# A windowed top-32 attention kernel: scores made two groups ahead, transposed weights in two buffers

## The edit

- TensorE makes the scores two groups ahead of the group VectorE works on (one before), ScalarE's copies of the scores stay one group ahead, and GpSimd expands the queries three groups ahead (two before).
- `WT` gets a second buffer. ScalarE's copy of the transposed weights stands behind the next group's Ln and two Exps (ahead of them before).
- `denominator` and `inverse_norm` go from the second section of a body to the third, behind the copy of the scores; `context` goes from the first to the second on TensorE; the later steps move to other sections, `query_norm` and `residual_t` of TensorE to the next body. `LAG` is 3, so the loop runs one body more.
- The norms move from bank 6 to bank 5, which the context has too; some setup pieces change banks and places (the Hebbian matrix goes from before the loop into its first body).

```diff
...
         W = sb("W", [P, SLOTS, P])
-        WT = sb("WT", [P, SLOTS, NS, QB, NH])
+        WT = sb("WT", [P, 2, SLOTS, NS, QB, NH])
         V = sb("V", [P, NS, 2, P])
...
         pD = bank[5][:, TOK:2 * TOK]
-        pN = bank[6][:, 0:TOK]
-        pH = bank[6][:, TOK:2 * TOK]
+        pN = bank[5][:, 0:TOK]
+        pH = bank[5][:, TOK:2 * TOK]
         pX = bank[7][:, 0:TOK]
...
         pM = [bank[2][:, 16:20], bank[1][:, 320:324]]
-        pT1 = [bank[0][:, :], bank[1][:, :], bank[0][:, :], bank[1][:, :]] + 4 * [bank[5][:, :]]
+        pT1 = [bank[0][:, :], bank[1][:, :], bank[0][:, :], bank[1][:, :]] + 4 * [bank[6][:, :]]
         pQ1 = [bank[6][:, :], bank[7][:, :], bank[6][:, :], bank[7][:, :]] + 4 * [bank[7][:, :]]
-        pmod = [bank[2][:, 0:4].rearrange("p (j b) -> p j b", b=B), bank[4][:, 2 * D:2 * D + 4].rearrange("p (j b) -> p j b", b=B)]
-        pF = bank[6][:, 0:D]
-        pH0 = bank[6][:, D:D + HD]
+        pmod = [bank[2][:, 0:4].rearrange("p (j b) -> p j b", b=B), bank[2][:, 8:12].rearrange("p (j b) -> p j b", b=B)]
+        pF = bank[5][:, 0:D]
+        pH0 = bank[5][:, D:D + HD]
...
-        LAG = 2
+        LAG = 3
...
-            def expand(i, u):
-
-                n = NU * i + u
+            def expand(n):
+
+                i, u = n // NU, n % NU
                 if known(n, GROUPS):
...
-            def ahead(i, u):
-
-                if u + 2 < NU:
-                    expand(i, u + 2)
-                else:
-                    expand(i + 1, u + 2 - NU)
-
             def body(i):
...
                 distance(n, 0)
-                ahead(i, 0)
+                expand(n + 3)
                 if i == 0:
+                    heb_matrix()
                     normed1(UNITS + 1)
-                gate(i - 1)
-                weigh(n, 0)
-                distance(n + 1, 1)
-                hebbian(i - 1)
-                ahead(i, 1)
-                if i == 0:
-                    normed1(UNITS + 2)
                 if i == 1:
...
                     pads(1)
-                refined(i - 1)
-                weigh(n + 1, 1)
-                scaled(i - 1)
-                distance(n + 2, 2)
-                gated(i - 1)
-                ahead(i, 2)
+
+                weigh(n, 0)
+                distance(n + 1, 1)
+                expand(n + 4)
+                gate(i - 1)
                 if i == 0:
-                    normed1(UNITS + 3)
-                weigh(n + 2, 2)
-                distance(n + 3, 3)
-                ahead(i, 3)
-                if i == 0:
-                    decoder_parts()
+                    normed1(UNITS + 2)
                 if i == 1:
...
                     squares(UNITS + 3)
+
+                weigh(n + 1, 1)
+                distance(n + 2, 2)
+                expand(n + 5)
+                hebbian(i - 1)
+                if i == 0:
+                    normed1(UNITS + 3)
+                refined(i - 1)
+
+                weigh(n + 2, 2)
+                distance(n + 3, 3)
+                scaled(i - 1)
+                expand(n + 6)
+                gated(i - 1)
+                if i == 0:
+                    decoder_parts()
...
                     need(act, wt_ready, n + 1)
-                    need(act, context_ready, i)
-                    a.activation(WT[:, u * GB:(u + 1) * GB].rearrange("p k s t h -> p k (s t h)"), pW[u % 2],
+                    need(act, context_ready, i - 1)
+                    a.activation(WT[:, i % 2, u * GB:(u + 1) * GB].rearrange("p k s t h -> p k (s t h)"), pW[u % 2],
                                  ACT.Copy).then_inc(wt_copied, 1)
...
                 scores(n + 1, 1)
-                if i == 2:
-                    a.preload_act_table_set(GELU)
-                    hidden(1)
-                weights_t(n - 1, 3, i - 1)
+                result(i - 3)
                 ln_distance(n, 0)
-                residual_t(i - 2)
                 distance(n, 0)
                 decay(n, 0)
+                weights_t(n - 1, 3, i - 1)
+                query_norm(i - 1)
                 if i == 0:
...
                 left_out(n, 0)
-                inverse_norm(i - 1)
-                denominator(i - 1)
                 scores(n + 2, 2)
+                residual_t(i - 2)
+                ln_distance(n + 1, 1)
+                distance(n + 1, 1)
+                decay(n + 1, 1)
+                weights_t(n, 0, i)
                 if i == 0:
...
                     modulated(UNITS + 1)
-                weights_t(n, 0, i)
-                ln_distance(n + 1, 1)
-                rstd(i - 2)
-                distance(n + 1, 1)
-                decay(n + 1, 1)
                 left_out(n + 1, 1)
-                normed_ff(i - 2)
                 scores(n + 3, 3)
-                if i == 0:
-                    queries(UNITS + 1)
-                    modulated(UNITS + 2)
                 if i == 2:
+                    a.preload_act_table_set(GELU)
+                    hidden(1)
+                if i == 3:
                     act.wait_ge(metric_product, 2)
...
                     softplus(1)
+                inverse_norm(i - 1)
+                denominator(i - 1)
+                ln_distance(n + 2, 2)
+                distance(n + 2, 2)
+                decay(n + 2, 2)
+                weights_t(n + 1, 1, i)
+                values(i)
+                if i == 0:
+                    queries(UNITS + 1)
+                    modulated(UNITS + 2)
                 if i == 1:
                     ffn_matrices()
-                weights_t(n + 1, 1, i)
-                ln_distance(n + 2, 2)
-                values(i)
-                distance(n + 2, 2)
-                decay(n + 2, 2)
                 left_out(n + 2, 2)
-                result(i - 2)
                 scores(n + 4, 0)
+                rstd(i - 2)
+                ln_distance(n + 3, 3)
+                distance(n + 3, 3)
+                decay(n + 3, 3)
+                normed_ff(i - 2)
+                weights_t(n + 2, 2, i)
                 if i == 0:
...
                     modulated(UNITS + 3)
-                weights_t(n + 2, 2, i)
-                ln_distance(n + 3, 3)
-                query_norm(i)
-                distance(n + 3, 3)
-                decay(n + 3, 3)
...
                     take8(1, 0)
-                if i == 3:
+                if i == 4:
                     metric(1)
...
                     dve.wait_ge(mod_product, 2)
-                    dve.wait_ge(spectrum_ready, 1)
                     modulation(1)
...
-            def scores(i, u):
-
-                n = NU * i + u
+            def scores(n):
+
+                i, u = n // NU, n % NU
                 if known(n, GROUPS):
...
             query_product(2)
+            modulation(1)
             query_product(3)
...
             hebbian()
-            modulation(1)
             gate_rows()
             pe.wait_ge(q2_ready, 1)
-            scores(0, 0)
+            scores(0)
+            scores(1)
             spectrum()
...
                     need(pe, wt_copied, NU * i + NU)
-                    need(pe, den_ready, i)
-                    need(pe, rden_ready, i)
-                    need(pe, context_copied, i)
+                    need(pe, qh_copied, i + 1)
                     ones = co("parity").rearrange("p (e c) -> p e c", e=2)
...
                         for h in range(4):
-                            own = WT[:, :, :, :, 2 * h + e]
+                            own = WT[:, i % 2, :, :, :, 2 * h + e]
                             taken = bass.AP(tensor=own.tensor, offset=own.offset,
...
                                                 V[:, s, e, h * PQ:(h + 1) * PQ],
-                                                WT[:, :, s, :, 2 * h + e], start=(e == 0), stop=(e == 1))
+                                                WT[:, i % 2, :, s, :, 2 * h + e], start=(e == 0), stop=(e == 1))
                     last.then_inc(context_ready, 1)
...
                 if known(k, SUPERS):
-                    need(pe, closed_ready, k)
-                    need(pe, qh_copied, k)
+                    need(pe, context_copied, k)
                     t.matmul(pN.rearrange("p (s t) -> p s t", s=NS), co("same_head"), streams(Q2, column(k), SQ),
...
                     need(pe, x1t_copied, k + 1)
-                    need(pe, lnq_ready, min(k + 2, SUPERS))
-                    need(pe, closed_ready, min(k + 2, SUPERS))
-                    need(pe, qh_copied, min(k + 2, SUPERS))
+                    need(pe, zr_ready, k)
                     for c in range(2):
...
                 n = NU * i
-                if i == 2:
-                    hidden(1)
-                if i == 3:
-                    pe.wait_ge(softplus_ready, 2)
-                scores(i, 1)
+                scores(n + 2)
                 if i == 0:
...
                     query_product(UNITS + 3)
-                    pe.wait_ge(h_ready, 2 * UNITS)
                 weights_t(n - 1, 3)
-                context(i - 1)
-                centred(i - 2)
```

(66 more changed lines are left out.)

## What the kernel has to compute

```python
dist = jnp.sqrt((diff * diff * m_h).sum(axis=-1) + 1e-08)
neg_d, loc = jax.lax.top_k(-dist, K)                  # K = 32 of WINDOW = 64
infl = jnp.exp(-topd)
infl = infl / (infl.sum(axis=-1, keepdims=True) + 1e-08)
context = jnp.einsum('btk,btkd->btd', infl, neighbor_v)
context = context + gate * 0.1 * heb_ctx
outs.append(q_h * context)
...
x = x + ga * attention(h)
h = _layernorm(x, axis=-1) * (1 + cb) + sb
x = x + gb * filter(h)
```

## Baseline

| what | before |
|---|---|
| time, median of 3 runs | 416.86 us (416.65 to 417.96) |
| the profiled execution: time, span | 414.25 us, 412.5 us |
| VectorE (DVE) busy | 361.6 us, 88% |
| TensorE (PE) busy | 307.4 us, 75% |
| ScalarE (ACT) busy | 271.5 us, 66% |
| GpSimd (POOL) busy | 261.1 us, 63% |
| mean granted clock of TensorE | 0.924 |

### Profiler output for the unedited kernel

The page is one execution under the profiler, slowest core; times in us unless marked ns, Lnnn a source line. Parts: engine busy times, 40 slices in busy tenths (PEclk is TensorE's granted clock), DMA queues, the critical chain, the costliest instruction groups (busy, mean ns, idle before and its releaser), DMA issues.

```text
span 412.5 us, 14549 instructions
## 1 busy us (share of the span) xinstructions
PE 307.4 (75%) x4798; PEld 210.6 (51%) x4798; DVE 361.6 (88%) x3193; ACT 271.5 (66%) x761; POOL 261.1 (63%) x354
## 2 busy tenths in 40 slices
PE   2894977696968777786868697777868686968565
PEld 1472545464645545454635565554546364645443
DVE  5699969979998989989898989899898989898811
ACT  2764667877776757677676667576767766775733
POOL 3376488776667676665666666765666666667420
PEclk9987789899998989898999989898989999898979
DMA  8100000000000000000000000000000000000000
GB/s 291 67 2 2 1 4 1 2 3 16 2 14 2 15 3 15 3 2 14 2 16 2 14 5 15 2 15 2 2 15 3 15 2 15 2 15 4 14 2 25
DMA packets 4395, 6.71 MB, mean 16 GB/s; under 512 B 480, under 2 KB 2784, under 8 KB 4320
## 3 DMA queue, kind: packets, MB, share of 16 engines
q1 hardware_dynamic: 3456, 4.20, 3.0%
q10 hardware_dynamic: 864, 1.59, 1.0%
HBM read 3.68 MB, written 2.10 MB: 14 GB/s over the span
## 4 chain that ended last, share of the span: by engine, by line
PE 44%; ACT 22%; issue 18%; POOL 9%; DVE 6%; DMA 1%; POOLq 0%
PE bank L1124 10%; POOL W L413 8%; PE bank L1140 8%; PE bank L1145 7%; ACT WT L647 5%; PE bank L1185 4%; PE bank L1116 3%; ACT Y L641 3%; ACT V L657 3%; ACT Y L628 2%; ACT Y L622 2%; PE bank L1080 2%; PE bank L1087 2%; PE bank L1154 2%; PE bank L1156 2%
## 5 line engine op out<-in xcount | busy, mean ns | idle before, releaser
L923 DVE MATCH_REPLACE8 R<-top,R 128x67 f32<-128x67 f32 x768 | 154.7, 214 | 0.0
L413 POOL TENSOR_TENSOR W<-Y,U 128x268 f32<-128x268 f32 x64 | 48.2, 754 | 112.7 <-ACT Y L641 101.3
L920 DVE MAX8 top<-R 128x8 f32<-128x67 f32 x768 | 117.2, 215 | 0.0
L1124 PE MATMUL bank<-CO,W 128*128 128x128 f32 x256 | 43.9, 296 | 73.9 <-POOL W L413 71.7
L647 ACT ACTIVATE WT<-bank 128x512 f32<-128x512 f32 x64 | 38.2, 597 | 54.1 <-PE bank L1124 53.9
L1124 PEld LDWEIGHTS bank<-CO,W 128*128 128x128 f32 x256 | 28.0, 145 | 85.1 <-POOL W L413 77.3
L395 POOL TENSOR_TENSOR A<-Q,HM 128x512 f32<-128x512 f32 x63 | 67.8, 1075 | 1.9 <-DVE MH L850 1.9
L923 DVE MATCH_VALUE_LOAD R<-top,R 128x8 f32 x768 | 61.2, 80 | 0.0
L920 DVE MAX8 first<-S 128x8 f32<-128x67 f32 x256 | 39.2, 216 | 20.5 <-ACT S L572 20.4
L923 DVE MATCH_REPLACE8 R<-first,S 128x67 f32<-128x67 f32 x256 | 51.6, 214 | 0.0
L1087 PEld LDWEIGHTS bank<-Q,A 128*32 128x32 f32 x2048 | 38.2, 112 | 22.0 <-POOL A L395 12.5
(11 more groups left out here) (149 smaller groups left out, 581.6 us busy)
## 6 DMA issues: line engine op xcount, KB each, us to landing
X<-x SPq DMA_DIRECT2D x8, 256.0 KB, 6.6
out<-OUT SPq DMA_DIRECT2D x16, 128.0 KB, 1.7
WE<-weights ACTq DMA_DIRECT2D x1, 369.5 KB, 5.9
WE<-weights ACTq DMA_DIRECT2D x1, 320.0 KB, 8.0
CO<-consts ACTq DMA_DIRECT2D x1, 320.0 KB, 8.8
CO<-consts ACTq DMA_DIRECT2D x1, 281.5 KB, 6.8
WE<-weights ACTq DMA_DIRECT2D x1, 193.0 KB, 4.0
CO<-consts ACTq DMA_DIRECT2D x1, 64.0 KB, 4.4
```

The lines of the kernel that those rows point to most:

```text
L413: g.tensor_tensor(frame, Y[:, u % 2], U[:, u % 2], ALU.mult).then_inc(weights_ready, 1)
L920: v.max(found[:, k], src[:, u % 2, k]).then_inc(top8_found, 1)
L923: v.match_replace(R[:, u % 2, k], found[:, k], src[:, u % 2, k], TAKEN).then_inc(marked if r < ROUNDS - 1 else group_taken, 1)
L1124: last = t.transpose(pW[u % 2][:, k], W[:, u * GB + k], ident)
```

## Forecast, written ahead of the run

The prediction took VectorE to bound the kernel: 416.9 us less 20.5 us of its idle time is 396.4 us, plus 1.5 us for first-body waits and 0.6 us for a longer tail gives 398.5 us, range 394.5 to 405.5.

## Measured

The edit saved 6.4% of the run time.

The changed kernel takes 389.62 us (median of 4 runs, 389.5 to 390.68) against 416.75 us: a ratio of 0.936 (95% interval 0.932 to 0.939), 27.1 us less. That is under the range of the prediction. The profiled execution took 389.72 us, with a span of 387.9 us and a mean granted clock of TensorE of 0.974.

What follows compares the result with a forecast made beforehand.

Steps and rivals of the forecast that it cites:

- 1.5 us kept back: Waits expected to remain in the first bodies, where the second batch's setup still lies: 1.5 us of the 20.5 us.
- VectorE sets the pace, and its idle time goes: VectorE bounds the kernel; its 20.5 us idle ahead of groups' first MAX8, nearly all put down to ScalarE's scores copy, goes.
- one late copy: ScalarE's copy of the scores of group n + 2, for which VectorE waits about 1.5 us in most bodies.
- The copy of the scores is late because it lies behind the denominator, and the scores behind the context: ScalarE stands 1.91 us for the context before the denominator's logarithm; the copy follows, and VectorE waits 1.38 us.
- Which part of the change carries it: Scores two groups ahead, earlier copy, later denominator and moved weights copy together put about one VectorE group between copy and use.
- Sum: Whole kernel: 416.9 less 20.5 is 396.4 us; with 1.5 us for first bodies and 0.6 us for the tail, 398.5 us.
- The tail: End of the kernel: 0.6 us longer, since one more result stands ahead of the last body's work.
- The other side: Denominators and values sharing the exponentials' section make ScalarE pacemaker; 14 bodies lose 1.4 plus 0.3 us, near 421 us; slower 0.05.

## Review

### Why the prediction was right in direction and too small

The main cause of the measured gain: before, ScalarE's in-order list set the pace. Its passes and its waits for TensorE (53.9 us for the transposes of the weights, 27.8 us for the context, 14.4 us for the scores, 10.0 us for the values) made a body about 22.4 us long, against 20.9 us of VectorE's work, and VectorE's 20.5 us of idle time were the difference. The change takes these waits out of the list (1.8, 0, 2.1 and 0 us), and VectorE becomes the pacemaker: its groups follow each other every 5.23 us. The proof is one edit made in both kernels: three more ScalarE passes a body, 17.3 us of work, cost 20.0 us in the kernel before and 2.8 us in the changed one.

Two steps of the prediction failed. It named the wrong pacemaker, VectorE; this did not spoil the size of the term it took from there. And its sum took VectorE's 20.5 us of idle time as all that the change could give, less 1.5 us kept back and 0.6 us for a longer tail: 18.4 us were forecast and 27.1 us came. Up to VectorE's last group 23.2 us were won, the tail became 1.4 us shorter, and 2.5 us lay in the base of the sum, a median from which a trace's microseconds were taken.

Point by point:

- *VectorE sets the pace, and its idle time goes.* The size was right: 20.5 us became 0.0. The reading behind it was not. The prediction took the engine with the highest busy share, 88%, and so the least idle time, for the pacemaker and its idle time for one late copy. Two views of the kernel before spoke against that: its chain of waits, here by engine, in which VectorE has 6%, and ScalarE's wait of only 4.1 us for VectorE. The chain gives TensorE 44%, twice ScalarE's share: a body's length is ScalarE's passes and the TensorE work that they wait for, and no run made TensorE's list alone longer.

```profile
PE 44%; ACT 22%; issue 18%; POOL 9%; DVE 6%; DMA 1%; POOLq 0%
```

- *The copy of the scores is late because it lies behind the denominator, and the scores behind the context.* That is where the list's lateness showed, not what made it. With both orders swapped in the kernel before, and nothing else, the time was 409.2 us; with the scores moved alone, 409.1 us; with the copy moved alone, 436.4 us. With the scores moved and the denominator a section later it was 429.3 us: the wait passed on to the next copy that needed TensorE (53.9 to 88.7 us), and TensorE's granted clock fell too (0.876 against 0.924). So in these runs a wait moved within the list came back at another pass of it.
- *Which part of the change carries it.* The prediction named the two-groups-ahead scores, the place of the copy and the denominator together. Undone one at a time in the changed kernel: the denominator back ahead of the copy, 444.1 us (54.5 us more); one WT, 395.6 us (6.0 us more); the WT copies ahead of the exponentials, 391.6 us (1.9 us more). The denominator's place behind the context, on ScalarE, is what the gain cannot do without in the changed kernel. The 54.5 us are not its share of the gain: they are the price of the old place with the context's new one, and TensorE's clock was lower there (0.883 against 0.974). The second buffer lets the next body's first copy pass the context; the copies' place is worth little once there is slack. Neither the context's new place on TensorE nor the scores two groups ahead was undone alone, so their shares stay open. Moving the scores alone in the kernel before gave 7.3 us by the medians, although ScalarE's four waits added up to the same there (105.6 against 106.1 us): the two traces are only 3.8 us apart, 3.3 us of it in ScalarE's busy time (271.5 against 268.2 us), and why that fell stays open.
- *Sum.* The step that failed is the one that took 20.5 us as all there was to gain and then left some of it. In the traces VectorE's last group starts 23.2 us earlier, not 19.0 (20.5 less 1.5): none of the 1.5 us left for the first bodies stayed, and VectorE's waits for the queries in the setup, which were not counted, fell from 6.9 to 4.4 us, nearly all of it in one wait of the second batch (3.6 to 1.0 us). The tail behind that start became 1.4 us shorter, where 0.6 us longer was forecast. And 2.5 us more lie in the base: the sum took microseconds of a trace from a median, and the profiled execution of the kernel before (414.25 us) was one of its shortest: the medians of its four sets of runs were 415.45 to 416.75 us.
- *The tail.* The prediction counted a result that now stands ahead. It missed that before, the last group's exponentials stood behind a WT copy and the query norm: VectorE ended at 390.70 us, but the mark of the taken ones came at 393.07 us. The last mark and weights, before:

```profile
393.07 0.50 ACT L634 ACTIVATE U<-R,eps 128x268 f32<-128x268 f32 x1
393.70 0.75 POOL L413 TENSOR_TENSOR W<-Y,U 128x268 f32<-128x268 f32 x1 [3.47 <-ACT Y L641]
```

After, where VectorE ends at 367.48 us:

```profile
367.52 0.52 ACT L635 ACTIVATE U<-R,eps 128x268 f32<-128x268 f32 x1 [0.76 <-DVE R L924]
...
368.17 0.75 POOL L420 TENSOR_TENSOR W<-Y,U 128x268 f32<-128x268 f32 x1 [1.59 <-issue]
```

  That is 2.3 us won; 1.1 us are given back before the context starts (2.6 us behind the weights before, 3.7 us after).
- *The other side* (ScalarE becomes the pacemaker and each body loses the wait again) had the order of things reversed: ScalarE already was.

The Trainium skill, page "Perfetto Trace Analysis", section "Identifying the Most-Contended Engine", says to take the engine of the highest occupancy as the one to optimise first. The kernel before does not agree: VectorE was busy 88% and ScalarE 66%, and it was ScalarE's list that set the time (three passes more, 20.0 us). The same page, "Optimization Strategy", says that the same gap coming back on the engine that should be saturated can mean too few buffers. Here the second WT, taken back alone in the changed kernel, was worth 6.0 of 27.1 us.

### What to carry to other kernels

Ask of the engine that waits whether the engine it waits for ever waits for it: where A idles for B and B hardly ever for A (here 20.5 against 4.1 us), neither directly nor through a third engine, B's in-order list is the suspect, however low its busy share, and its waits are part of its length. A few idle passes added to that list show whether it is so. Then move every consumer of a slow producer so far down that list that the producer has ended by then, and check what stands next behind it, or the wait only changes its name; check also where the engine that is waited for now stands idle itself, since in two of these runs its clock fell there. Work out a gain from the trace against that execution's own time, not against the median of others.

### What was not expected of the hardware

The recorded length of VectorE's instructions is not their step. In the kernel before the first MAX8 of a group has 216 ns on average and its MATCH_VALUE_LOAD 80 ns, in the changed kernel 206 and 70 ns, in the changed kernel with the WT copies back ahead of the exponentials 238 and 103 ns, and the step from group to group, where VectorE does not wait, is 5.23 us in all three.

TensorE's lower clock does not lengthen all its work alike. In the kernel before, at a granted clock of 0.50, the first half of the context took 1.84 us from its start to that of the second half, and 1.82 us at 1.00 in the changed kernel. The first part of a group's scores (8 matmuls) took 1.12 us at 0.50, in the kernel before with the denominator a section later, and 0.66 us at 1.00.
